# Three stages of a six-stage decoder kernel rescheduled: the routed product one batch at a time, the sparse MLP's second pair of x turned earlier, the local attention normalised in halves

**Profiler page.** One profiled execution on the slowest core, in us unless ns is written; L12 is line 12 of the kernel. 1 busy time (PEld: TensorE's weight loads), 2 busy tenths in 40 slices (PEclk: granted clock), 3 DMA queues, 4 the chain that ended last, 5 costly groups with the idle time before them and its releaser, 6 DMA issues. The chain is left out here.

```text
span 4633.9 us, 60126 instructions
## 1 busy us (share of the span) xinstructions
PE 4190.0 (90%) x19346; PEld 2357.5 (51%) x19346; DVE 2764.8 (60%) x6191; ACT 1842.1 (40%) x3523; POOL 498.7 (11%) x434
## 2 busy tenths in 40 slices
PE   8999997988896999698679999999999897997998
PEld 4555553666563555365345556565656443443444
DVE  4454544666665444248688687868687706886222
ACT  3343433555552111026466464646465503332000
POOL 0000000000002455410001010101101000000111
PEclk9999998999997999899889999999999998999999
DMA  3010101111113333587266869696968544443211
GB/s 133 28 41 27 41 23 45 52 56 56 53 41 112 119 152 152 207 294 243 93 212 225 275 206 305 196 305 203 300 202 290 178 166 130 152 138 122 106 68 68
DMA packets 167932, 673.39 MB, mean 145 GB/s; under 512 B 19857, under 2 KB 21778, under 8 KB 165650
## 3 DMA queue, kind: packets, MB, share of 16 engines
q1 hardware_dynamic: 167698, 670.36, 42.5%
HBM read 572.24 MB, written 72.88 MB: 139 GB/s over the span
## 5 line engine op out<-in xcount | busy, mean ns | idle before, releaser
L2266 PE MATMUL g_ps<-g_ring,g_xT 128*128 128x344 f32 x3584 | 1060.8, 458 | 72.1 <-ACT g_u L2153 19.6
L2266 PEld LDWEIGHTS g_ps<-g_ring,g_xT 128*128 128x128 f32 x3584 | 685.2, 192 | 439.4 <-issue 34.4
L2337 PE MATMUL g_ps<-g_ring,g_sT 128*128 128x512 f32 (+1 forms) x1408 | 610.7, 593 | 2.8 <-ACTq L2184 1.8
L2171 ACT ACTIVATE g_spare_act<-g_high,g_small 128x1504 bf16<-128x1504 uint16 x256 | 394.3, 1541 | 252.3 <-DVE g_small L1965 194.8
L2171 ACT ACTIVATE g_spare_act<-g_low,g_small 128x1504 bf16<-128x1504 uint16 x256 | 394.2, 1541 | 127.0 <-DVE g_small L1965 116.6
L2337 PEld LDWEIGHTS g_ps<-g_ring,g_sT 128*128 128x128 f32 (+1 forms) x1408 | 265.0, 190 | 336.3 <-issue 330.6
L1938 DVE TENSOR_SCALAR_CACHE_REDUCE g_spare<-g_low,g_small 128x1248 uint16<-128x1248 uint16 x256 | 376.8, 1509 | 15.6 <-issue 5.7
L1938 DVE TENSOR_SCALAR_CACHE_REDUCE g_spare<-g_high,g_small 128x1248 uint16<-128x1248 uint16 x256 | 376.4, 1508 | 2.5
L593 PE MATMUL a_ps<-a_wqkv,a_xT 128*128 128x512 f32 x768 | 338.1, 594 | 0.0
L1997 DVE TENSOR_TENSOR g_u<-g_u,g_ps 128x344 f32<-128x344 f32 x276 | 138.4, 510 | 218.1 <-PE g_ps L2266 196.0
L529 ACT ACTIVATE a_probs<-a_ps,a_nmax 128x128 f32<-128x128 f32 x512 | 181.3, 366 | 215.8 <-DVE a_nmax L438 207.6
(11 more groups left out here) (271 smaller groups left out, 5639.6 us busy)
## 6 DMA issues: line engine op xcount, KB each, us to landing
g_ring<-w_sums SPq DMA_DIRECT2D x256, 688.0 KB, 5.1
g_ring<-in_w_gu SPq DMA_DIRECT2D x192, 688.0 KB, 5.2
g_ring<-in_w_down SPq DMA_DIRECT2D x160, 512.0 KB, 3.7
m_blocks<-in_w_gu SPq DMA_DIRECT2D x16, 1376.0 KB, 8.4
w_sums<-m_blocks SPq DMA_DIRECT2D x32, 688.0 KB, 3.7
c_vf<-c_vf SPq DMA_DIRECT2D x64, 256.0 KB, 3.8
a_xn<-in_x SPq DMA_DIRECT2D x16, 512.0 KB, 4.0
a_xr<-in_x SPq DMA_DIRECT2D x16, 512.0 KB, 3.5
```

Of the source, the lines that this page charges most:

```text
L2171: nc.scalar.activation(spare_act[:, p, :], keys[:, p, DVE_COLS:I], ACT.Sign, scale=-1.0, bias=trial[:, p:p + 1], accum_out=signs[:, p:p + 1])
L2266: last = nc.tensor.matmul(PS[:, bank, 0:WIDE], xT[:, half, a, c, :], ring[:, slot, c * WIDE:(c + 1) * WIDE], start=(c == 0), stop=(c == HC ...
L2337: last = nc.tensor.matmul(PS[:, 2 * p + own, :], sT[0:q, p, c, :], ring[0:q, slot, h * BANK:(h + 1) * BANK], start=(c == 0), stop=(c == le ...
```

**Timings so far.**

| | value |
|---|---|
| time before, median of 3 | 4615.58 us (4611.54 to 4619.35) |
| profiled execution | 4636.07 us, span 4633.9 us |
| TensorE matmul (PE) busy | 4190.0 us, 90% |
| VectorE (DVE) busy | 2764.8 us, 60% |
| ScalarE (ACT) busy | 1842.1 us, 40% |
| GpSimd (POOL) busy | 498.7 us, 11% |
| mean granted TensorE clock | 0.961 |
| mean DMA rate | 145 GB/s |

**Reference program.**

```python
# 2: local attention along the 1024 columns, 8 heads of 16 channels, window 16
q, k, v = Wq@x + bq, Wk@ctx + bk, Wv@ctx + bv
attn = softmax(einsum('bhdt,bhdtw->bhtw', q, k_win) * scale); out = Wo@(attn*v_win) + bo
...
# 4: sparse MLP, 2752 inner columns; the half with the smallest |s| of each row is set to 0
s = silu(x @ w_gate.T); s[smallest half by |s|] = 0; y = (s * (x @ w_up.T)) @ w_down.T
...
# 6: routed product, 8 experts of rank 16
y = x @ W_base.T + b_base + sum_e sparsemax(x @ W_router.T + b_router)[e] * (x @ lora_A[e]) @ lora_B[e]
```

**Modification.** Local attention: the first x is loaded first, only the edges of the two padded tiles are cleared, the context's load waits for nothing, and the first batch is normalised ahead of the wait for the prepared constants, the second one later. The multiply that divides a batch is two multiplies of half the width, each with its own signal, and each half of the output projection waits for its own. Sparse MLP: the second pair is turned in the middle of the first gate product, into banks 0 to 3, and three counts are made ahead of the second pair's gate product. Routed product: each engine goes batch by batch; the next batch is turned between the two halves of the base product, the raise comes after the second half, the drains of TensorE are gone, and each weight has its own semaphore.

```diff
+        MADE = 12
...
-                sp.dma_start(ident[:, :], eye).then_inc(loaded, 16)
+                open_slots(sp, x_tile + c_tile + norm.landed)
+                norm.load_one(sp, 0, 0)
                 sp.dma_start(w[:, :, :], w_x).then_inc(loaded, 16)
                 sp.dma_start(bias[:, :], b_x).then_inc(loaded, 16)
                 sp.dma_start(par[:, :], parity).then_inc(loaded, 16)
+                sp.dma_start(ident[:, :], eye).then_inc(loaded, 16)
+                sp.dma_start(mask[:, :], band).then_inc(loaded, 16)
                 sp.dma_start(vrow[:, :], v_row).then_inc(loaded, 16)
-                sp.dma_start(mask[:, :], band).then_inc(loaded, 16)
-                open_slots(sp, x_tile + c_tile + norm.landed)
 
                 def load_ctx(it, p):
                     sp.wait_ge(c_tile[p].free, c_tile[p].turn(it))
                     sp.dma_start(cpad[:, p, LEFT:LEFT + D], rows(ctx_in, it, p)).then_inc(c_tile[p].full, 16)
 
-                norm.load_one(sp, 0, 0)
+                load_ctx(0, 0)
                 norm.load_one(sp, 0, 1)
-                sp.wait_ge(made, 2)
-                load_ctx(0, 0)
                 load_ctx(0, 1)
...
-                pool.memset(cpad[:, :, :], 0.0).then_inc(made, 1)
                 pool.memset(norm.nhalf[:, :], -0.5).then_inc(made, 1)
-                pool.memset(kpad[:, :, :], 0.0).then_inc(made, 1)
+                for padded in (cpad, kpad):
+                    pool.memset(padded[:, :, 0:LEFT], 0.0).then_inc(made, 1)
+                    pool.memset(padded[:, :, LEFT + D:PADDED], 0.0).then_inc(made, 1)
                 pool.memset(ones[:, :], 1.0).then_inc(made, 1)
...
-                v.wait_ge(made, 10)
-                norm.vector(v, 0)
+                norm.stats_one(v, 0, 0)
+                norm.apply_one(v, 0, 0)
+                v.wait_ge(made, MADE)
...
-                    whole = o[:, p, :, :, :].rearrange("p i e q -> p (i e q)")
-                    nc.vector.tensor_tensor(whole, whole, rsum[:, p, :, :].rearrange("p i n -> p (i n)"), ALU.mult)
-                    v.drain().then_inc(o_ready, 1)
+                    for h in range(2):
+                        part = o[:, p, 8 * h:8 * (h + 1), :, :].rearrange("p i e q -> p (i e q)")
+                        nc.vector.tensor_tensor(part, part, rsum[:, p, 2 * h:2 * h + 2, :].rearrange("p i n -> p (i n)"),
+                                                ALU.mult).then_inc(o_ready, 1)
...
                 second_queries(0, 0, project_at("q1", None, 0, False))
+                norm.stats_one(v, 0, 1)
+                norm.apply_one(v, 0, 1)
...
-                        act.wait_ge(o_ready, b - 1)
+                        act.wait_ge(o_ready, 2 * (b - 1))
...
-                    pe.wait_ge(o_ready, b + 1)
                     for h, (bank, turn_) in enumerate(where):
+                        pe.wait_ge(o_ready, 2 * b + (h + 1))
...
+SECOND_TURNED = 2
+COUNTS_FIRST = 3
...
                     if first:
+                        some(COUNTS_FIRST)
                         for q in range(STEPS):
                             gate_step(1, 1, q, lambda at: some(1))
...
-                def x_taken(j, half):
+                def x_taken(j, half, bank=4):
                     for n, to in enumerate((A11, A12, A21, A22)):
                         act.wait_ge(x_turned, 4 * j + (n + 1))
-                        nc.scalar.activation(xT[:, half, to, :, :], PS[:, 4 + n, :].rearrange("p (c t) -> p c t", c=HC),
+                        nc.scalar.activation(xT[:, half, to, :, :], PS[:, bank + n, :].rearrange("p (c t) -> p c t", c=HC),
                                              ACT.Copy).then_inc(xT_ready, 1)
...
                 for q in range(STEPS):
                     gate_p1(0, q)
                     silu(0, 0, q)
-                x_taken(1, 1)
+                    if q == SECOND_TURNED - 1:
+                        x_taken(1, 1, 0)
...
-                            if not (first or second) and q == 0:
-                                some(1)
+                            if q == 0 and not second:
+                                some(COUNTS_FIRST if first else 1)
                             gate_p1(j + 1, q)
...
-                def turn_x(j, first=None):
+                def turn_x(j, bank=4, start=False):
 
                     for n in range(4):
                         p, i = n // 2, n % 2
                         if i == 0:
                             pe.wait_ge(norm.ready[p], j + 1)
-                        if not (isinstance(j, int) and j == 0):
-                            if first is None:
-                                pe.wait_ge(sT_ready, len(TURNS) * (j - 2) + (EARLY + n + 1))
-                            else:
-                                pe.wait_ge(gate_taken, NT * STEPS)
+                        if not start:
+                            pe.wait_ge(sT_ready, len(TURNS) * (j - 2) + (EARLY + n + 1))
                         for c in range(4 * i, 4 * i + 4):
-                            last = nc.tensor.transpose(PS[:, 4 + n, (c % 4) * P:(c % 4 + 1) * P],
+                            last = nc.tensor.transpose(PS[:, bank + n, (c % 4) * P:(c % 4 + 1) * P],
                                                        norm.xn[:, p, c * P:(c + 1) * P], ident[:, :])
...
                         if m >= 4:
                             bank_free(j, m - 4, gate_first, gate_taken)
+                        elif isinstance(j, int) and j == 1:
+                            bank_free(0, LOADS_W - 4 + m, gate_first, gate_taken)
                         product(half, m // NP, m % NP, gate_load(j, m), gate_full)
+                        if isinstance(j, int) and j == 0 and m == NP * SECOND_TURNED - 1:
+                            turn_x(1, 0, start=True)
...
-                turn_x(0)
+                turn_x(0, start=True)
                 gate(0, 0)
-                turn_x(1, first=True)
...
+        def uses(last):
+            found = []
+            for p in range(2):
+                found.append(((p, "h"), (5 * p,)))
+                found.append(((p, "y0"), (1 + 5 * p,)))
+                if not (last and p == 1):
+                    found.append(((p, "xT"), (2, 3)))
+                found.append(((p, "hT"), (5 * p,)))
+                found.append(((p, "y1"), (4 + 3 * p,)))
+            return found
+
+        banks = Banks(sem, "bank", 8, [(("xT",), (2, 3))], uses(False), uses(True))
...
+                norm.load_one(sp, 0, 0)
+                sp.dma_start(ident[:, :], eye).then_inc(ident_loaded, 16)
+                sp.dma_start(wa[:, :, :], w_la.rearrange("(c p) n -> p c n", p=P)).then_inc(wa_loaded, 16)
+                sp.dma_start(br[:, :], b_router.to_broadcast([P, ROUTED])).then_inc(br_loaded, 16)
+                norm.load_one(sp, 0, 1)
                 load_columns(sp, wb, w_base, columns(D), wb_loaded)
...
+                def step(b, it, p, last):
+                    if not last:
+                        norm.load_one(sp, it + 1, p)
+                    if not is_first(b):
+                        store(it if p else it - 1, 1 - p)
+                    if not (last and p == 1):
+                        residual(it if p == 0 else it + 1, 1 - p)
...
+                def step(b, it, p, last):
+                    if not last:
+                        pool.wait_ge(norm.var_ready[p], it + 2)
+                        norm_power(nc, norm.st[:, p, :], norm.nhalf[:, :]).then_inc(norm.rstd_ready[p], 1)
+                    if not (last and p == 1):
+                        bias(it if p == 0 else it + 1, 1 - p)
...
+                def step(b, it, p, last):
+                    if p == 1:
+                        add(it, 0, last)
+                    elif not is_first(b):
+                        add(it - 1, 1, False)
+                    route(b, it, p, at("h", it, p, last))
+                    if not last:
+                        norm.stats_one(v, it + 1, p)
+                        norm.apply_one(v, it + 1, p)
...
+                def step(b, it, p, last):
+                    if not (last and p == 1):
+                        x_turned(1 - p, at("xT", it, p, last))
+                    ((bank, turn),) = at("hT", it, p, last)
+                    act.wait_ge(full[bank], turn)
+                    nc.scalar.activation(hT[:, p, :], PS[:, bank, 0:P], ACT.Copy).then_inc(free[bank], 1)
+                    act.drain().then_inc(hT_ready, 1)
...
+                def step(b, it, p, last):
+                    low_rank(b, p, at("h", it, p, last))
+                    base(p, 0, at("y0", it, p, last))
+                    if not (last and p == 1):
+                        turn_x(it if p == 0 else it + 1, 1 - p, at("xT", it, p, last))
+                    turn_h(b, p, at("hT", it, p, last))
+                    base(p, 1, at("y1", it, p, last))
+                    if is_first(b):
+                        pe.wait_ge(wlb_loaded, 16)
+                    pe.wait_ge(hT_ready, b + 1)
```

(156 more changed lines are left out.)

49 lines of the change are left out of this document (11 added, 38 removed).

**Predicted.** TensorE, busy for 90% of the span, was taken to bound all three stages except one stretch of the sparse MLP, where VectorE does. The terms 28 + 15 + 4 + 12 = 59 us gave 4556 us, range 4534 to 4582 us.

**After the run.** The edit saved 1.3% of the run time.

The changed kernel takes 4561.18 us (median of 4 runs, 4557.54 to 4566.85), against 4616.06 us before (median of 4, 4611.54 to 4619.35). That is 54.9 us or 1.2% less by the medians. The ratio is 0.9868, with a 95% interval of 0.9843 to 0.9893. The profiled execution of after took 4557.54 us. That of before took 4636.07 us, 20 us above its median, so the two traces differ by 78 us where the medians differ by 55. One of the ten executions of the kernel in the last experiment took 8248.8 us at a mean granted clock of 0.498, and it is left out of that kernel's median.

A forecast was written before the change was run, and what follows sets the result against it.

The forecast's parts named there:

- Routed product, steady batches: Routed product, every batch: matmuls put over TensorE's waits for ScalarE's copies (12.5 and 6.9 us) and 6.6 us gaps; 24 us.
- Start of the routed product: Ahead of the routed product's first turn (18.9 us): loading x first saves 4 us, part lost to base weights.
- Local attention, halves: Local attention, TensorE's 14 waits for the dividing multiply: halves signal earlier, about 1.1 us each, 15 us.
- Local attention, start: Local attention's start: the 5.2 us wait for the bias column, moved ahead of the first normalisation, gives some 4 us.
- Sparse MLP: Sparse MLP, first pair: early turns and three counts fill VectorE's idle 16.19 us; its chain shortens by about 12 us.
- The way to the other side: Routed product: TensorE waits for VectorE, 3 us per batch; clock half a per cent lower; near 4630 us; slower 0.02.

The follow-up runs named there:

- the last experiment: The kernel before with only the local attention changed, its dividing multiply made whole again without the drain behind it: 4623.83 us, ratio 0.9993.
- the serial order: Kernel with the new routed product alone, without TensorE's drains, but both base halves, turn h, raise, then turn next x: 4610.88 us, ratio 0.9968.

**Why the prediction was right in the total, and where its steps were wrong.**

The prediction said 4556 us, 59 us less: 28 from the routed product, 15 and 4 from the local attention, 12 from the sparse MLP. Measured are 4561.18 us, 54.9 us less. Each part was also run by itself: the routed product gave 45.5 us, the sparse MLP 7.1, the local attention 3.7 (which its time alone can't tell from nothing), together 56.2. So the total was near by luck: the routed product gave 17.5 us more than forecast and the local attention 15.3 us less.

**The main cause is the routed product, by its order and its missing drains together.** With its new form alone the kernel took 4576.5 us, against 4622.0 us before. In the new order TensorE turns the next x between the halves of the base product and raises h behind the second half, and without drains it goes from one group of matmuls to the next with no gap: from the first turn to the last raise 297.3 us instead of 341.1, of it 2.0 us idle instead of 30.7, and 295.3 us busy instead of 310.4.

**Routed product, steady batches: the waits for ScalarE read rightly, the rest misread, the term too small.** The prediction took 24 us for TensorE's waits for the turned x (12.5 us), for the turned h (6.9 us) and for 6.6 us of gaps ahead of the turns of x, and said that matmuls would be put over all of them. Measured: 28.7 us of idle time and 15.1 us of busy time. The order does cover the waits for ScalarE: with the new order and the drains put back they fall from 19.4 to 0.8 us. It does not cover the gaps; they belong to the drains. In the old order without drains the gaps with no releaser fall from 10.2 to 0.8 us, and in the new order with drains they are 16.6 us. The term also left out two things. One was the gap of 0.22 us ahead of each turn of h. The larger one was that every gap also costs the overlap of two neighbouring matmuls. Matmuls of 128x512 last 592 ns each in the records, and sixteen in a row take 7.03 us, so they follow each other every (7.03 - 0.59) / 15 = 0.43 us; a gap exposes the 0.16 us between the two. With about four gaps in each of 16 batches that is 10 of the 15.1 us. The other 5 us stand in the records behind the gaps, which are longer: 1.98 us instead of 1.88 for the raise, 2.12 instead of 2.02 for the low-rank product, 1.09 instead of 1.04 for a turn of x and 0.32 instead of 0.27 for a turn of h, 0.30 us in a batch. Why they are longer stays open. On the overlap, the Trainium skill states in "TensorE: Matmul & The Clock Gate", section "Step-by-step: what each phase is for", that the end of one matmul overlaps the start of the next, and that a single one can't hide it. Section "Single matmul latency" of the same page of the Trainium skill puts the constant part of a bf16 matmul at 166 ns at full clock. The trace agrees, for float32, with 163 ns (592 less 429).

**The drains: not in the prediction at all.** It gave the whole gain to the order. With the new order and TensorE's drains put back the kernel took 4613.0 us, which can't be told from before; with the drains gone and the old order 4610.9 us. Either half of the change alone brings 9 to 11 us, and both bring 45.5. In the stretch from the first turn to the last raise it is 11.0 us for the order alone, 15.4 us for the drains alone (with VectorE and SyncE going batch by batch, which was not run apart), and 43.8 us for both. A drain costs little where TensorE waits anyway: the waits for ScalarE are 0.77 and 0.42 us in a batch with drains, and 0.78 and 0.40 us without. Where TensorE doesn't wait, a drain showed about 0.30 us of gap and 0.16 us of lost overlap.

**Start of the routed product: expected 4 us, got none.** Loading x first doesn't bring the first turn forward. In the trace with the new routed product alone (VectorE and TensorE, start and duration):

```profile
4268.24 0.69 DVE L85 BATCH_NORM_STATS2 r_st<-r_xn 128x6 f32<-128x512 f32 x1 [10.90 <-DMA r_xn<-x]
...
4273.36 0.69 DVE L85 BATCH_NORM_STATS2 r_st<-r_xn 128x6 f32<-128x512 f32 x1 [3.31 <-DMA r_xn<-x]
...
4275.08 0.80 DVE L95 TENSOR_SCALAR r_xn<-r_xn,r_st 128x1024 f32<-128x1024 f32 x1
...
4275.98 1.94 PE L2917 MATMUL r_ps<-r_ident,r_xn 128*128 128x128 f32 x8 [19.37 <-DVE r_xn L95]
```

VectorE takes the statistics of both batches before it normalises the first. The second x is now loaded behind four others, and VectorE stands idle for it. Here the first turn comes 11.45 us after GpSimd's first operation of the stage. In four traces with the new routed product it is 11.5 to 12.9 us, and in four with the old one 11.0 to 13.2 us.

**Local attention, halves: expected 15 us, got none.** The prediction read TensorE's 14 waits of up to 1.7 us as waits for the multiply that divides a batch. The line of that wait named VectorE's copy of mixed values out of PSUM, which stands behind the multiply, a maximum and a subtraction in VectorE's order; the projection writes the bank that this copy frees. In one batch both halves are done at 1139.3 us, the copy ends at 1141.7 us, and the projection starts there. With the multiply whole again and no drain behind it, the 14 waits are the same 21.0 us. What the waits did lose, 0.2 us each (1.72 and 1.52 us in the traces), is VectorE's drain behind the multiply.

**Local attention, start: expected 4 us, got 3.** The wait for the bias column, which stands behind the first normalisation, fell from 5.2 to 1.0 us, but TensorE's first matmul waits 15.0 us for the constants instead of 13.8, as their loads now stand behind the x. From the stage's first GpSimd operation to the first projection of q it is 9.2 us instead of 12.1.

**Sparse MLP: right in the first pair.** The prediction subtracted the delay by the turns (4 us) from VectorE's idle 16.19 us and got 12. With the sparse MLP alone changed the trace has 12.3 us in the first pair, and the kernel took 7.1 us less (4.6 to 19 us by its interval). The turns cost 2.5 us, VectorE reached its search 3.6 us later in the trace of the changed kernel (70.5 us behind the first gate matmul instead of 67.0), and three counts filled the hole. The prediction put VectorE's idle time down to turning and copying. These were over at 2039.0 us in the trace of before, and TensorE then stood until 2046.30 us for a load of weights, which SyncE had behind the load of the next x, and that behind the turn. The early turn took this wait away too. What it didn't foresee is that 2 us come back later in the stage.

**The way to the other side**, a routed product that is held up by VectorE and a lower granted clock, did not come: TensorE waits for VectorE nowhere in the stage's steady part, and the mean granted clock was 0.964, against 0.961. The 4630 us given for it are also not the sum of its terms: 4616 us less 28 and half of the other gains (15.5), plus 48 (3 us in 16 batches) and 23 (half a per cent), is about 4643 us.

**What to carry to other kernels.**

Count the places where TensorE stops, not only how long it stands: each stop costs the gap and 0.16 us of overlap here, and a drain that the program asks for makes a stop where the new order has just removed one. Here the waits and the drains taken away together gave 45.5 us, and either alone 9 to 11 us.

When a wait names a releaser, look up its line before giving the wait to the operation you mean to change: other work may stand between, and then only what moves that work helps. The same goes for a load moved forward while the engine that uses it still waits for the load behind it.

**What the runs showed that was not expected.**

The stage of the local attention, unchanged in its code, took 654.2, 654.7, 654.9, 667.7 and 668.1 us in five executions, with a mean granted clock of 0.96 in the three short ones and 0.94, 0.93 in the two long ones. The changed one took 650.8 us at 0.96 and 664.4 us at 0.94; with the multiply whole again it took 661.2 us at 0.94. Compared at like clock, the change is worth 3 to 4 us, and the halves are no better than the whole multiply; the traces of before and after taken whole would have said 16.9. In the third stage, which no kernel here changes, TensorE once waits 10 to 11 us in some traces (10.4 in the trace of before, 10.8 with the sparse MLP alone changed, 11.4 with the serial order) and under 2 us in the others. What decides it stays open.

A drained TensorE also shows the end of a loop turn. With the new order and the drains put back, the gap between raise and low-rank product was 0.31 us inside a turn of the loop and 0.68 us at its end. Without drains and in the new order neither is seen.
